# Graph attention, 8192 nodes: four more key blocks go whole, the last chunk's sums share one PSUM tensor, and the mean of x is taken two steps later

## The diff under test

`FULL` goes from 52 to 56: steps 52 to 55 now hold one key block for all tiles, with halved masks and weights; steps 56 to 59 are the pairs for tiles 0 to 3, and 60 to 63 those for tiles 4 to 7, all taken tile by tile. The sums of the last chunk lie in `acc_a` alone, and the epilogue's transposes and projections go to `acc_b`. TensorE's sum of x comes after step 56 instead of 54, and ScalarE waits for it after mask 57 instead of 56. The two x pieces of the last chunk are asked for one step later. VectorE takes the first two units' sums after the weights of step 61, and TensorE puts the first two transposes behind the first products of tiles 4 and 5.

```diff
-X_PIECES += [(5, 0, 8, 44), (5, 8, 12, 47)]
+X_PIECES += [(5, 0, 8, 45), (5, 8, 12, 48)]
...
-HALVED = list(range(52))
-FULL = 52
+HALVED = list(range(56))
+FULL = 56
...
-LAST_PLACE = [(0, 0), (0, 1), (1, 0), (1, 1), (0, 0), (0, 1), (1, 0), (2, 0)]
+LAST_PLACE = [(0, 0), (0, 1), (1, 0), (1, 1), (2, 0), (2, 1), (0, 2), (1, 2)]
...
-SCORE_AFTER = {4: [2], 10: [3], 12: [4], 22: [5], 24: [6], 33: [7], 36: [8], 46: [9], 47: [10]}
+SCORE_AFTER = {4: [2], 10: [3], 12: [4], 22: [5], 24: [6], 33: [7], 36: [8], 47: [9], 48: [10]}
-X_MEAN_AFTER = 54
-X_MEAN_READY_AFTER = 56
+X_MEAN_AFTER = 56
+X_MEAN_READY_AFTER = 57
...
-        x_mean_ps = acc_a[:, 2, 0:D]
-        st_ps = [... for bank in (acc_a[:, 2, :], r_ps[:, 0, :])]
-        h_ps = [acc_a[:, i, 0:2 * D]... for i in range(2)]
+        x_mean_ps = acc_b[:, 2, 0:D]
+        st_ps = [... for bank in (acc_b[:, 2, :], r_ps[:, 0, :])]
+        h_ps = [acc_b[:, i, 0:2 * D]... for i in range(2)]
...
-            return (acc_a, acc_b)[t // (T // 2)], *LAST_PLACE[t]
+            return acc_a, *LAST_PLACE[t]
...
             pair_weights(NB - 4, 0)
-            sums(0)
             pair_weights(NB - 4, 1)
-            sums(1)
             pair_weights(NB - 3, 0)
             pair_weights(NB - 3, 1)
+            sums(0)
+            sums(1)
+            reciprocals(0)
             pair_weights(NB - 2, 0)
-            reciprocals(0)
             pair_weights(NB - 2, 1)
...
             for i in range(FULL, NB - BY_TILE):
                 pe.wait_ge(s_z, blocks_of(i)[1] + 1)
-                if i == FULL:
-                    pe.wait_ge(s_copied, NC - 2)
-                if i == FULL + PAIRS:
-                    pe.wait_ge(s_copied, NC - 1)
...
                 if i == X_MEAN_AFTER:
                     pe.wait_ge(s_xs, 1)
                     pe.wait_ge(s_const, 2)
+                    pe.wait_ge(s_copied, NC - 1)
                     nc.tensor.matmul(x_mean_ps, ones[:, :], x_sum[:, :], start=True, stop=True).then_inc(s_xm, 1)
...
-            transposes(0)
-            transposes(1)
             products_of(first, 0, 2)
             products_of(second, 0, 2)
+            transposes(0)
+            transposes(1)
```

More of the change, by code:

```diff
@@ L190, in build @@
         spread_ps = [acc_set[1][:, 2, 0:P]] + [acc_set[c][:, 2, 0:P] for c in range(1, NC)]
-        x_mean_ps = acc_a[:, 2, 0:D]
-        st_ps = [bank[:, 0:2 * P].rearrange("p (t d) -> p t d", d=P) for bank in (acc_a[:, 2, :], r_ps[:, 0, :])]
-        h_ps = [acc_a[:, i, 0:2 * D].rearrange("p (t d) -> p t d", d=D) for i in range(2)]
+        x_mean_ps = acc_b[:, 2, 0:D]
+        st_ps = [bank[:, 0:2 * P].rearrange("p (t d) -> p t d", d=P) for bank in (acc_b[:, 2, :], r_ps[:, 0, :])]
+        h_ps = [acc_b[:, i, 0:2 * D].rearrange("p (t d) -> p t d", d=D) for i in range(2)]
         def place(c, t):
@@ L899, in _ @@
             first, second, third, fourth = LAST_TILES
+            products_of(first, 0, 2)
+            products_of(second, 0, 2)
             transposes(0)
             transposes(1)
-            products_of(first, 0, 2)
-            products_of(second, 0, 2)
             products_of(first, 2, 4)
```

## The computation

```python
Wh = h @ W                                   # h: 8192 x 128, W: 128 x 128
s_key, s_qry = Wh @ a1, Wh @ a2
e = leaky_relu(s_qry[:, None] + s_key[None, :], negative_slope=0.2)
scores = where(adj > 0, e, -1e9)             # adj: 8192 x 8192, int32
attention = softmax(scores, axis=1)
h_prime = attention @ Wh
x = layernorm(x + elu(h_prime))
```

## Baseline

| what | value |
|---|---|
| time, median of 3 runs | 142.19 us (141.55 to 142.94) |
| the profiled execution's own time | 140.97 us |
| its span on the slowest core (4) | 139.1 us |
| spans of the 8 cores | 137.0 to 139.1 us |
| TensorE busy | 130.0 us, 93% |
| VectorE busy | 116.2 us, 84% |
| ScalarE busy | 106.2 us, 76% |
| GpSimd busy | 52.0 us, 37% |
| mean DMA rate | 278 GB/s over the span |
| chain that ended last | PE 62%, DMA 23%, DVE 5%, ACT 3% |

### One profiled run, no edit

How to read it: one execution, slowest core, us unless ns; L and a number is a source line. 1 busy time by engine, 2 the same in 40 slices (tenths; PEclk the granted TensorE clock), 3 DMA queues, 4 the chain that set the end, 5 groups by cost and what they waited for, 6 DMA issues and landing times.

```text
span 139.1 us, 3187 instructions; the slowest of 8 cores (137.0 to 139.1 us)
## 1 busy us (share of the span) xinstructions
PE 130.0 (93%) x1104; PEld 126.8 (91%) x1104; DVE 116.2 (84%) x273; ACT 106.2 (76%) x239; POOL 52.0 (37%) x36
## 2 busy tenths in 40 slices
PE   6887997999999999999999999999999999999940
PEld 6857996999999999999999999999999899999920
DVE  0579779999799759989779889869997968999893
ACT  3349497888498966879987878967879999762782
POOL 2000000600056397019595008697008999400000
PEclk9999999999999999999999999999999999999998
DMA  5899999999999999999999999999999999300022
GB/s 131 172 305 343 325 328 350 337 336 335 340 345 325 281 329 303 323 340 345 314 342 338 346 330 349 340 286 298 310 340 328 329 353 337 114 2 0 7 75 75
DMA packets 11825, 38.62 MB, mean 278 GB/s; under 512 B 1312, under 2 KB 2208, under 8 KB 11808
## 3 DMA queue, kind: packets, MB, share of 16 engines
q1 hardware_dynamic: 11664, 38.15, 84.3%
q10 hardware_dynamic: 144, 0.26, 0.5%
HBM read 37.88 MB, written 0.52 MB: 276 GB/s over the span
## 4 chain that ended last, share of the span: by engine, by line
PE 62%; DMA 23%; DVE 5%; ACT 3%; SPq 3%; issue 3%; ACTq 0%
PE acc_a L797 32%; PE acc_b L797 28%; DMA adj<-stream 23%; ACT mask L423 2%; DVE wts L589 1%; SPq L298 1%; DVE dot L565 1%; SPq L287 1%; PE acc_a L866 1%; DVE wts L599 1%; DVE x_all L674 0%; DVE stats L700 0%; ACT ln_var L498 0%; PE acc_b L816 0%; PE acc_a L856 0%
## 5 line engine op out<-in xcount | busy, mean ns | idle before, releaser
L423 ACT ACTIVATE mask<-adj 128x512 bf16<-128x512 int32 (+1 forms) x114 | 70.7, 665 | 15.7 <-DMA adj<-stream 15.4
L589 DVE SCALAR_TENSOR_TENSOR wts<-r_ps,u,mask 128x512 f32<-128x512 f32 x104 | 71.5, 744 | 10.3 <-ACT mask L423 10.2
L797 PE MATMUL acc_b<-z_all,wts 128*128 128x129 f32 x608 | 71.2, 276 | 1.3 <-DVE wts L589 1.2
L797 PEld LDWEIGHTS acc_b<-z_all,wts 128*128 128x128 f32 x608 | 69.4, 192 | 2.3 <-issue 1.2
L797 PE MATMUL acc_a<-z_all,wts 128*128 128x129 f32 x416 | 47.9, 276 | 0.3 <-DVE wts L599 0.3
L797 PEld LDWEIGHTS acc_a<-z_all,wts 128*128 128x128 f32 x416 | 47.1, 192 | 0.6 <-issue 0.4
L440 ACT ACTIVATE z_all<-x_all,z_all 128x128 f32<-128x128 f32 x64 | 24.3, 388 | 0.0
L337 POOL TENSOR_TENSOR x_acc<-x_acc,x_all 128x1024 f32<-128x1024 f32 (+1 forms) x8 | 14.6, 1826 | 23.9 <-DVE b_arg L583 23.9
L599 DVE SCALAR_TENSOR_TENSOR wts<-r_ps,u,mask 128x512 f32<-128x512 f32 x24 | 16.8, 744 | 2.5 <-ACT mask L423 2.0
L357 POOL TENSOR_TENSOR z_all<-z_all,f 128x1032 f32<-128x1032 f32 x5 | 9.5, 1905 | 12.8 <-DVE b_arg L583 12.7
L346 POOL TENSOR_TENSOR dot<-x_all,k_key 128x1024 f32<-128x1024 f32 (+1 forms) x6 | 10.9, 1819 | 4.0 <-DMA x_all<-stream 4.0
(11 more groups left out here) (71 smaller groups left out, 63.5 us busy)
## 6 DMA issues: line engine op xcount, KB each, us to landing
adj<-stream SPq DMA_DIRECT2D x64, 512.0 KB, 18.7
x_all<-stream SPq DMA_DIRECT2D x5, 512.0 KB, 18.3
x_all<-stream SPq DMA_DIRECT2D x5, 256.0 KB, 18.7
out<-x_all SPq DMA_DIRECT2D x3, 128.0 KB, 1.9
x_all<-stream ACTq DMA_DIRECT2D x1, 256.0 KB, 3.1
out<-x_all SPq DMA_DIRECT2D x2, 64.0 KB, 1.7
wa_t<-stream SPq DMA_DIRECT2D x1, 65.0 KB, 2.5
k_qry<-stream SPq DMA_DIRECT2D x1, 64.0 KB, 16.6
```

Of the source, the lines that this page charges most:

```text
L423: return nc.scalar.activation(mask[:, i % MASK_SLOTS, lo:hi], adj[:, i % ADJ_SLOTS, lo:hi], ACT.Relu, scale=OPEN)
L589: return nc.vector.scalar_tensor_tensor(out=wts[:, i % W_SLOTS, lo:hi], in0=r[:, lo:hi], scalar=u[:, i:i + 1], in1=mask[:, i % MASK_SLOTS, ...
L797: return nc.tensor.matmul(acc(c, t), lhs, z_all[:, j, :], start=j == START[c] and place(c, t)[2] == 0, stop=j == END[c] - 1, skip_group_ch ...
```

## Timing with the edit

Change in run time: +1.3%.

| | before | changed |
|---|---|---|
| time, median (range) | 142.01 us (141.55 to 142.94) | 144.01 us (143.77 to 144.26) |
| profiled execution's own time | 140.97 us | 143.88 us |
| span of its slowest core | 139.1 us (core 4) | 142.1 us (core 1) |
| TensorE busy | 93% | 92% |
| ScalarE busy | 76% | 75% |

The changed kernel takes 1.0127 times as long, with a 95% interval of 1.0094 to 1.016. It is slower by about 2 us.

A forecast was written before the change was run, and what follows sets the result against it. TensorE was taken to set the pace. VectorE's next sums about 2.6 us late, with a little slack given back, made +2.2 us: 144.4 us, range 142.8 to 145.4 us; chance of slower by over 1%: 0.76.

The forecast's parts named there:

- stops for about 1 us before step 58: TensorE before step 58: weights ready at about 120.6 us, wanted at 119.7, so it stops about 1 us.
- mask 58 starts near 118.1 us: ScalarE after mask 57: waiting for and copying the sum of x starts mask 58 at about 118.1 us, before at 116.35.
- 1.81 us for a step: TensorE from step 52 on: pace of about 1.81 us a step, reaching step 52 at 108.4 and ending step 56 at 117.5.
- the last weights end near 129.4 us: VectorE in the last steps: ends the last weights near 129.4 us, where before it was 126.8.
- TensorE is 2.2 us late: TensorE at the last weights: needed them at 127.3 us with 0.5 us to spare, so about 2.2 us late.
- VectorE's work between mask 58 and the last weights: VectorE from 119.15 us: twelve halves of weights at nearly 0.74 us, two sums of 0.41 us, a reciprocal and a scaling.
- about 0.4 us back as slack: End of the kernel: VectorE's next sums come about 2.6 us later; a little slack given back makes +2.2 us.
- +2.2 us: Whole kernel: the forecast sum of the change's effects, a loss of 2.2 us, giving 144.4 us.
- four scalings of z: ScalarE behind mask 58: four scalings that used to be done by then, 0.69 us for two.
- 0.27 us back: TensorE before step 52: its idle wait for both halves of the weights, 0.27 us, goes.
- The rival: Waiting masks run without gaps, TensorE's lead absorbs them, only 0.27 us counts: 141.9 us; chance of within 1%: 0.18.
- the x pieces and the choice of banks: Later requests for x pieces and the new bank choice: claimed to move no visible wait.

## Afterwards

### Why the prediction came out right, and which terms did not

The main cause of the 2 us is one wait on ScalarE. It starts its work in the order of the program, and in the changed kernel it copies the sum of x after mask 57, while TensorE makes that sum only after step 56. TensorE runs more than a step behind the masks there, so ScalarE stands still for about 2 us, and mask 58 is made only when TensorE has begun the last step for which it has weights. TensorE then stops for 1.06 us. VectorE, which also stood idle meanwhile, has no slack for the last weights and ends them 2.0 us later, counted from the start of step 52 (20.1 against 18.1 us, medians of the cores), and all behind them follows. With ScalarE's copy put two masks later, and everything else of the change kept, the kernel took 140.29 us, against 139.95 us for the kernel before on the same chip (ratio 1.0014, 0.9978 to 1.0051). With the late sum alone put into the kernel before, it took 141.56 us (ratio 1.0157, 1.0089 to 1.0225). The changed kernel's own ratio is 1.0127.

- The prediction said that TensorE sets the pace behind step 52, that it stops for about 1 us before step 58, and that mask 58 starts near 118.1 us. On core 4, the core that it was worked out for, mask 58 starts at 118.31 us, and the stop is 1.06 us there and on the seven other cores. Its 1.81 us for a step is not the quotient of the row that it cites (5.60 us for three steps, 1.87 us), but it fits: from the start of step 52 to the sum behind step 56 core 4 took 8.93 us, 1.79 us a step.
- It said that the last weights end near 129.4 us, 2.6 us later than before, and that TensorE is 2.2 us late. On core 4 they end at 128.87 us, 2.1 us later, and TensorE's last long group starts at 129.01 instead of 127.28 us, 1.7 us later. The term that was too large is VectorE's work between mask 58 and the last weights: it summed the durations, about 10.2 us, and measured were 9.48 us (119.39 to 128.87 us on core 4), as instructions back to back overlap. Twelve halves of weights, charged at nearly the 0.74 us that one lasts, follow each other at 0.66 to 0.72 us.
- It counted VectorE 2.6 us late and then gave about 0.4 us back as slack, as TensorE had had 0.5 us to spare: +2.2 us. By the medians none of it came back. VectorE's next sums start at 130.98 instead of 128.89 us on core 4, 2.1 us later, just as the last weights, and by the medians of the cores the span behind step 52 grew by 2.0 us, as did the stretch to the last weights. The two errors are opposite and of nearly one size, so that its +2.2 us came so close to the measured +2.0 us is in part luck.
- It named the four scalings of z that stand behind mask 58 in the changed kernel and gave them no term. The last weights come 0.4 us later there than with the late sum alone (20.1 against 19.7 us from step 52), and the scalings, which there keep VectorE short of masks, are the likely reason; no run isolates it.
- It gave 0.27 us back because step 52 need not wait for both halves of its weights. That wait stood in the profile of one core of eight before; the seven others had no such wait to win back. The step from one core's row to all cores was wrong, and small.
- Before the experiments it was expected that 0.8 us of the loss would stay once the copy was moved, as two sums, a reciprocal and a scaling now stand among the last weights. The measured rest is 0.34 us between the medians (0.25 us without one execution of 160.83 us), inside the interval, and from step 52 to the last weights 18.2 us against 18.1 us. As long as the masks are in time VectorE has the room: on core 1 it even waited 0.47 us for TensorE before those sums.
- The rival, that TensorE's lead absorbs the late masks, failed because the lead was one step (1.81 us) and the round trip from the sum to step 58 took 3.24 us. The last four masks did run without a gap, but VectorE, which had stood idle for 2.2 us on core 1, could not catch up in the steps that were left.
- That the x pieces and the choice of banks matter little held for the pieces: with them put back the kernel stayed slow (142.35 us, ratio 1.0189). The banks were not tried alone; the kernel with all of the change but the early copy, which has them, is not measurably slower than before.

The Trainium skill, page TensorE: Matmul & The Clock Gate, section Architectural detail: the array is 16× 32×32, not 1× 128×128, says that ScalarE and VectorE take their queue strictly in order. The timelines agree: in the changed kernel mask 58 started 0.17 us after the start of the copy on core 1, and with the copy moved behind mask 59 it started 2.37 us before TensorE began the sum. The Trainium skill, page Perfetto Trace Analysis, section Identifying the Most-Contended Engine, prefers the busy share of the weight loads to that of the matmuls for judging how near TensorE is to its limit. Here the first fell from 91% to 90% and the second from 93% to 92%: in this case neither average finds the cause, and the list of waits does.

### What to carry to other kernels

When a small result is moved to a later step of one engine, look at every engine that waits for it, and at what stands behind that wait in its order: the cost is the round trip from the producer back to itself, less the work that it has in hand meanwhile. Put the reader of a result where its engine would arrive after the producer anyway; here two masks later cost nothing measurable, as GpSimd's addition that needs it still came in time (on core 1 it ended at 119.98 us, and VectorE needed it at 121.81 us). One mask later was not tried. And count from a common event (here the start of step 52) when cores or executions reach the end part at different times.

### What the runs showed of the hardware

A wait in the middle of an engine's order can be of different length on each core (1.75 to 3.57 us over the 24 cores of three kernels) and yet cost each the same: the 1.06 us before step 58 came out alike on all eight cores in all three kernels that have the late sum with the early copy. VectorE's weights of 128 x 512 last 0.74 us in the profile, but five of them back to back took 3.38 us.
